# Turning the routed experts' activations by transposing transfers instead of on TensorE

**Trace summary.** One profiled execution on the slowest core, in us unless ns is written; L12 is line 12 of the kernel. 1 busy time (PEld: TensorE's weight loads), 2 busy tenths in 40 slices (PEclk: granted clock), 3 DMA queues, 4 the chain that ended last, 5 costly groups with the idle time before them and its releaser, 6 DMA issues.

```text
span 779.5 us, 19034 instructions
## 1 busy us (share of the span) xinstructions
PE 680.9 (87%) x5965; PEld 460.6 (59%) x5966; DVE 511.0 (66%) x1130; ACT 438.4 (56%) x837; POOL 341.0 (44%) x338
## 2 busy tenths in 40 slices
PE   3589999999998579989999999999998999557885
PEld 2457767767765435554666666665556899334443
DVE  6878888887885884542232333324777888878885
ACT  3467887888787534434555555553343433047774
POOL 3046655656667017700334344415750566214341
PEclk9779999999999578999999999999999999759998
DMA  6633434333430004421354555536652450000001
GB/s 190 209 99 104 128 116 127 103 113 121 110 107 3 22 19 149 149 64 34 115 169 153 176 155 165 168 113 207 234 170 72 143 188 1 0 2 15 27 27 42
DMA packets 76116, 83.99 MB, mean 108 GB/s; under 512 B 28578, under 2 KB 61218, under 8 KB 76068
## 3 DMA queue, kind: packets, MB, share of 16 engines
q1 hardware_dynamic: 72996, 74.98, 31.5%
q0 software_dynamic: 3072, 8.39, 3.1%
HBM read 43.90 MB, written 29.10 MB: 94 GB/s over the span
## 4 chain that ended last, share of the span: by engine, by line
PE 58%; DVE 20%; issue 9%; ACT 7%; DMA 2%; DVEq 1%; POOL 1%; ACTq 1%; PEldq 0%; POOLq 0%; PEld 0%; SPq 0%
PE ps L1636 6%; PE ps L1637 6%; PE ps L1638 6%; PE ps L1686 5%; PE ps L1755 5%; PE ps L1688 4%; PE ps L1687 4%; DVE smax L1150 2%; PE ps L1756 2%; PE ps L1698 2%; PE ps L1563 2%; PE ps L1578 2%; PE ps L1565 2%; PE ps L1579 2%; PE ps L1543 2%
## 5 line engine op out<-in xcount | busy, mean ns | idle before, releaser
L731 POOL TENSOR_TENSOR plo<-probs,phi 128x512 f16<-128x512 f32 x96 | 116.1, 1218 | 85.0 <-ACT probs L883 84.3
L1276 DVE SCALAR_TENSOR_TENSOR act<-ps,sil 128x512 f32<-128x512 f32 x71 | 49.0, 690 | 126.1 <-ACT sil L919 126.1
L919 ACT ACTIVATE sil<-ps 128x512 f32<-128x512 f32 x71 | 42.3, 596 | 100.1 <-PE ps L1688 56.3
L880 ACT ACTIVATE phi<-ps 128x512 f16<-128x512 f32 x128 | 77.5, 606 | 35.9 <-PE ps L1579 33.1
L773 POOL TENSOR_TENSOR kvs<-wstage 128x512 f32<-128x512 f32 x32 | 42.1, 1317 | 119.9 <-DMA wstage<-in_keys 79.6
L1150 DVE TENSOR_REDUCE smax<-ps 128x4 f32<-128x512 f32 x128 | 85.8, 681 | 7.8 <-PE ps L1565 7.6
L925 ACT ACTIVATE ahi<-act 128x512 f16<-128x512 f32 x71 | 44.7, 630 | 61.9 <-DVE act L1276 61.9
L883 ACT ACTIVATE probs<-ps 128x512 f32<-128x512 f32 x128 | 77.2, 603 | 1.7 <-POOL plo L731 1.7
L1280 DVE TENSOR_TENSOR alo<-act,ahi 128x512 f16<-128x512 f32 x71 | 49.4, 696 | 43.0 <-ACT ahi L925 43.0
L1686 PE MATMUL ps<-whi,xsT 128*128 x156 | 59.8, 384 | 4.1 <-issue 3.5
L1563 PE MATMUL ps<-mqk,c 128*128 128x512 f16 x128 | 50.5, 395 | 14.8 <-issue 8.0
(11 more groups left out here) (250 smaller groups left out, 2014.7 us busy)
## 6 DMA issues: line engine op xcount, KB each, us to landing
wstage<-in_experts SPq DMA_DIRECT2D x32, 384.0 KB, 3.2
kv_rows<-kvs SPq DMA_DIRECT2D x32, 384.0 KB, 2.5
kv<-kv_rows SPq DMA_DIRECT2D x16, 768.0 KB, 4.4
y_rows<-ys SPq DMA_DIRECT2D x39, 128.0 KB, 1.7
x_rows<-zeros SPq DMA_DIRECT2D x7, 640.0 KB, 4.9
wstage<-in_experts SPq DMA_DIRECT2D x16, 192.0 KB, 2.4
ctxT<-in_ctxT SPq DMA_DIRECT2D x8, 256.0 KB, 2.7
qst<-qhi SPq DMA_DIRECT2D x16, 128.0 KB
```

The source lines that it names most:

```text
L731: pool.tensor_tensor(plo[:, tr % 4, :], probs[:, tr % 2, :], phi[:, tr % 4, :], ALU.subtract).then_inc(plo_ready[0], 1)
L880: a.activation(phi[:, tr % 4, :], ps[:, 2 + tr % 2, :], ACT.Exp, scale=SCALE)
```

**Starting point.**

| what | before |
|---|---|
| time, median of 3 runs | 782.79 us (781.07 to 783.29) |
| the profiled execution: time, span | 781.39 us, 779.5 us |
| busy in the span: TensorE, VectorE, ScalarE, GpSimd | 87%, 66%, 56%, 44% |
| 440 to 480 us (in the routed loop): TensorE, ScalarE busy | 40.00 us, 22.04 us |
| granted clock of TensorE, 440 to 480 us | 1.00 |
| share of the 16 DMA engines, 440 to 480 us | 0.53, at 164 GB/s |
| copy of a turned block to `actT` by ScalarE | 1.01 us each, 39 times |
| issue of a plain transfer on SyncE's queue in the loop | 0.33 to 0.36 us |

**Computes.**

```python
flat_idx = top_indices.reshape(-1)
sorted_pos = jnp.argsort(flat_idx, stable=True)
permuted = x[sorted_pos // TOPK]
...
for e in range(E):
    mask = (expert_ids == e)[:, None]
    f1 = permuted * mask @ w1[e]          # 256 -> 2 x 512
    g, u = jnp.split(f1, 2, axis=-1)
    act = jax.nn.silu(g) * u
    out = out + jnp.where(mask, act @ w2[e], 0.0)   # 512 -> 256
...
shared = jax.nn.silu(x @ w_gate) * (x @ w_up) @ w_down
return (combined + shared).reshape(b, s, h)
```

**Change tried.** The 8 transposes on TensorE and the copy by ScalarE go. SyncE issues two transposing transfers for each block, from `ahi` and from `alo` straight to `actT`, after the block's row load in the same queue. The plain transfers of the loop (stores of `ys`, loads of keys, stores of products) are issued by ScalarE. Down of a block waits for the landing of both transfers. The function `alone` waits on a semaphore with a value held in a register, after a wait that is always met.

```diff
+            def turn_half(n, u, half):
+                src, ready = ((ahi, ahi_ready), (alo, alo_ready))[half]
+                alone(sp, ready, n + (U_ROUTED + 1))
+                sp.dma_start(actT[u][:, half, :].rearrange("p (c r) -> p c r", c=INTER // P), src[u][:], transpose=True).then_inc(act_turned[u], 16)
...
             def rows_step(n, nr):
                 if nr + 2 < BLK:
                     next_rows(n + 2, nr % 2)
-                if 0 <= nr - 2 < BLK:
-                    store_rows(n - 2, nr % 2)
-                m, mr = n - (KV_LAG + 2), nr - (KV_LAG + 2)
-                if 0 <= mr < CHUNKS:
-                    store_products(m, mr % 2)
-                    if mr + 2 < CHUNKS:
-                        load_keys(m + 2, mr % 2)
...
+                if nr < BLK:
+                    if nr >= 2:
+                        alone(sp, y_done, n + (U_ROUTED - 1))
+                    for half in range(2):
+                        turn_half(n, nr % 2, half)
...
-            def act_out(n, u):
-                a.wait_ge(at_full, n + 1)
-                a.activation(actT[u][:].rearrange("p h i -> p (h i)"), ps[:, 5, :].bitcast(F16), ACT.Copy).then_inc(at_ready, 1)
...
             def routed_step(n, nr):
                 u = nr % 2
                 if nr < BLK:
                     expert_act(n + U_ROUTED, u)
-                if nr < BLK:
-                    expert_hi(n + U_ROUTED, u, False)
-                if 0 <= nr - 1 < BLK:
-                    act_out(n - 1, 1 - u)
+                    expert_hi(n + U_ROUTED, u, False, n * 16 - 16 * u if nr >= 2 else None)
                 if 0 <= nr - 2 < BLK:
                     y_out(n - 2, u, nr - 2)
-
-            routed_loop(a, routed_step)
+                    store_y(n - 2, u)
+                m, mr = n - KV_AT, nr - KV_AT
+                if 0 <= mr < CHUNKS:
+                    store_products(m, mr % 2)
+                    if mr + 2 < CHUNKS:
+                        load_keys(m + 2, mr % 2)
...
-            def turn_act(n, u, nr):
-                if nr >= 1:
-                    alone(pe, at_ready, n)
-                pe.wait_ge(alo_ready, n + (U_ROUTED + 1))
-                for half, src in enumerate((ahi, alo)):
-                    for ic in range(INTER // P):
-                        at_i = half * INTER + ic * P
-                        mm = pe.transpose(ps[:, 5, :].bitcast(F16)[:, at_i:at_i + P], src[u][:, ic * P:(ic + 1) * P], ident16)
-                mm.then_inc(at_full, 1)
...
             def routed_down(n, u, off, nr):
                 if nr >= 2:
                     alone(pe, ys_ready, n - 1)
-                pe.wait_ge(at_ready, n + 1)
+                alone(pe, act_turned[u], n * 16 + (32 - 16 * u))
```

More of the change, by code:

```diff
@@ L53 @@
 KV_LAG = 3
+KV_AT = KV_LAG + 2
 F2 = 512
@@ L403, in build @@
             sem(n) for n in ("up_done", "sil_ready", "act_ready", "ahi_ready", "alo_ready", "y_done", "shared_added"))
-        at_full, at_ready = sem("at_full"), sem("at_ready")
+        act_turned = [sem(f"act_turned{i}") for i in range(2)]
         xs_loaded = [sem(f"xs_loaded{i}") for i in range(2)]
@@ L629, in load_rows @@
                 sp.dma_start(xsT[u][:], x_rows[bass.ds(n * P, P), :], transpose=True).then_inc(xs_loaded[u], 16)
-            def store_rows(n, u):
-                sp.wait_ge(ys_ready, n + 1)
-                sp.dma_start(y_rows[bass.ds(n * P, P), :], ys[u][:]).then_inc(y_stored[u], 16)
+            def turn_half(n, u, half):
+                src, ready = ((ahi, ahi_ready), (alo, alo_ready))[half]
+                alone(sp, ready, n + (U_ROUTED + 1))
+                sp.dma_start(actT[u][:, half, :].rearrange("p (c r) -> p c r", c=INTER // P), src[u][:], transpose=True).then_inc(act_turned[u], 16)
             sp.wait_ge(rows_scattered, 16 * TOPK * B)
@@ L641, in next_rows @@
                 load_rows(n, u)
[L643 to L648, removed]
             sp.wait_ge(late_lo, SHG * CH)
-            load_keys(0, 0)
-            load_keys(1, 1)
+            for u in range(2):
+                sp.dma_start(ks[u].rearrange("p b i -> p (b i)"), t["keys"][u]).then_inc(ks_loaded[u], 16)
             def rows_step(n, nr):
@@ L656, in rows_step @@
                     next_rows(n + 2, nr % 2)
-                if 0 <= nr - 2 < BLK:
-                    store_rows(n - 2, nr % 2)
-                m, mr = n - (KV_LAG + 2), nr - (KV_LAG + 2)
-                if 0 <= mr < CHUNKS:
-                    store_products(m, mr % 2)
-                    if mr + 2 < CHUNKS:
-                        load_keys(m + 2, mr % 2)
[L665 to L672, removed]
+                if nr < BLK:
[3 more added lines that the diff above has]
+                        turn_half(n, nr % 2, half)
+            routed_loop(sp, rows_step)
             sp.wait_ge(y_done, U_LATE)
@@ L919, in expert_act, with expert_hi @@
                 a.activation(sil[u][:], ps[:, 2 * u, :], ACT.Silu, scale=QUNIT).then_inc(sil_ready, 1)
-            def expert_hi(idx, u, freed):
+            def expert_hi(idx, u, freed, turned=None):
                 if freed:
                     a.wait_ge(y_done, idx - 1)
+                if turned is not None:
+                    alone(a, act_turned[u], turned)
                 a.wait_ge(act_ready, idx + 1)
@@ L952, in y_out, with store_y, load_keys, store_products @@
                 a.activation(ys[u][:], ps[:, 6 + u, 0:D], ACT.Copy).then_inc(ys_ready, 1)
+            def store_y(n, u):
+                a.wait_ge(ys_ready, n + 1)
+                a.dma_start(y_rows[bass.ds(n * P, P), :], ys[u][:]).then_inc(y_stored[u], 16)
+            def load_keys(m, u):
+                a.dma_start(ks[u].rearrange("p b i -> p (b i)"), t["keys"][bass.ds(m, 1)].rearrange("a p x -> p (a x)")).then_inc(ks_loaded[u], 16)
+            def store_products(m, u):
+                a.wait_ge(kvs_ready, m + 1)
+                a.dma_start(kv_rows[bass.ds(m, 1)].rearrange("a p x -> p (a x)"), kvs[u][:].rearrange("p b x -> p (b x)")).then_inc(kv_stored[u], 16)
             def routed_step(n, nr):
@@ L957, in routed_step @@
                     expert_act(n + U_ROUTED, u)
-                if nr < BLK:
-                    expert_hi(n + U_ROUTED, u, False)
-                if 0 <= nr - 1 < BLK:
-                    act_out(n - 1, 1 - u)
+                    expert_hi(n + U_ROUTED, u, False, n * 16 - 16 * u if nr >= 2 else None)
                 if 0 <= nr - 2 < BLK:
                     y_out(n - 2, u, nr - 2)
-            routed_loop(a, routed_step)
+                    store_y(n - 2, u)
[4 more added lines that the diff above has]
+                        load_keys(m + 2, mr % 2)
+            lo, hi = KV_AT, CHUNKS + KV_AT - 2
+            for n in range(lo):
+                routed_step(n, n)
+            with a.Fori(0, (hi - lo) // 2) as i:
+                for o in range(2):
+                    routed_step(2 * i + (lo + o), lo + o)
+            for n in range(hi, BLK + 2):
+                routed_step(n, n)
             with a.Fori(0, GROUPS - SHG) as i:
@@ L1722, in routed_step @@
                     routed_up(n, u, place(ahead[u]), nr)
-                if 0 <= nr - 1 < BLK:
-                    turn_act(n - 1, 1 - u, nr - 1)
                 if nr + 2 < BLK:
```

**Forecast.** SyncE's issuing was to replace TensorE as the limit at 4.27 us a block: 782.8 - 5 (loop gain) + 1.5 (loop's end) = 779 us. Predicted 778.5 us, range 765 to 798.

**Outcome.** The kernel now needs 1.5% more time.

| | before | after |
|---|---|---|
| time, median | 782.64 us | 793.82 us (792.22 to 795.81, 4 runs) |
| ratio to before, 95% interval | | 1.0147 (1.0118 to 1.0176) |
| span of the profiled execution | 779.5 us | 794.0 us |
| first up of the routed loop to first matmul of the shared expert after it | 351.84 to 528.61: 176.8 us | 351.92 to 539.81: 187.9 us |
| one block in steady state (from silu to silu, 365 to 520 us) | 4.41 us | 4.66 us |

The kernel became 1.5% slower, and the loop of the routed blocks alone has grown by 11.1 us, as much as the median.

What follows compares the result with a forecast made beforehand.

Steps and rivals of the forecast that it cites:

- TensorE is the limit before, and its transposes are worth 17.5 us: Routed loop: TensorE busy throughout at 4.41 us a block; without 8 transposes of 0.45 us, 3.96 us, gaining 39 x 0.45.
- SyncE's issuing is the new limit: Routed loop after the change: three transposing loads of 1.20 us per block occupy SyncE's queue, costing more than TensorE's 3.96 us.
- A block costs SyncE 4.27 us: Routed loop: 3.6 us of issues plus gaps of 0.2 to 0.25 us each; 37 x 0.14 = 5 us gained.
- The last blocks lose about 1.5 us at the loop's end: End of routed loop: the 2.7 us landing is uncovered there, losing about 1.5 us against transposes and copy.
- what follows the loop only shifts: After the routed loop: the later work was taken to shift with the loop's end, with no term of its own.
- The sum: Whole kernel: 782.8 - 5 + 1.5 = 779 us, with 778.5 us put down as the prediction.
- The landing is covered in the steady state: Routed loop: the 2.7 us landing is hidden, since down of a block comes two steps after its up.
- ScalarE stays far from the limit: Routed loop: ScalarE loses a 1.01 us copy and gets three plain issues of about 0.35 us, without becoming the limit.
- The rival, 4.8 us a block: Routed loop: SBUF-source issues or transfers in flight cost 1.4 us each, kernel about 798 us; chance of slower by over 0.3%: 0.34.

**Why the prediction was wrong.**

The forecast was 778.5 us, faster by 0.5%, in a range of 765 to 798 us; 793.8 us were measured, in the range but on the other side.

- **TensorE is the limit before, and its transposes are worth 17.5 us: right.** With plain transfers in place of the turning ones and the key products left out, a block took 3.90 us against 4.41 and the kernel 764.4 us against 781.8.
- **SyncE's issuing is the new limit: right, and it is the main cause of the slowdown.** SyncE issues three transposing transfers for each block, the row load and the two that turn the activations. The chain of waits from 440 to 480 us of the changed kernel lies on SyncE's queue alone. Three transposing issues and the gaps between them make 4.66 us, more than the 4.41 us that TensorE needed with its transposes in; over the loop this is 11.1 us. With the two added transfers made plain, at the same bytes, the kernel fell from 793.8 to 775.3 us.
- **A block costs SyncE 4.27 us: this is the step that failed, by its size.** I took three issues of 1.20 us, 3.60 together, and gaps that make up the rest, 0.67 us. Measured were issues of 3.88 us and gaps of 0.78 us, 4.66 us together. Both terms were too small, and the forecast gain of 0.14 us a block became a loss of 0.25. The issues stretch while the DMA engines are loaded (share 0.90 after, 0.53 before): with the stores of the key products cut to a sixteenth of their bytes the share was 0.65, the issues 3.66 us, and the kernel 8.5 us faster than the changed one. And the gap at SyncE's loop branch, once in two blocks, is 0.7 us and not 0.2: with SyncE's steps written out without a loop the kernel was 5.4 us faster than the changed one, at 788.5 us. The difference of 0.39 us a block between 4.27 and 4.66 is 14 us over 37 blocks, nearly all of the miss of 15 us.
- **The last blocks lose about 1.5 us at the loop's end: right, with 1.7 us.** From silu of the last block to the shared expert's first matmul it was 1.7 us more. That what follows the loop only shifts held for the work, but not for the clock: in the profiled execution after the change the granted clock was 0.51 for the first 6 us there, against 1.00 before, and the part behind the loop took 3.3 us more. The forecast had no term for it.
- **The sum.** Its terms give 779.3 us; the 778.5 us put down are 0.8 us less, without a reason given.
- **The landing is covered in the steady state: not tested alone.** It grew from 2.7 to 3.4 us for the rows, and TensorE did wait for the landed rows (14.6 us) and for the turned low parts `alo` (6.9 us); but as the chain runs through SyncE's issues without a break, these waits end late because the issues start late. Each turned part had been ready for 0.9 us or more when its issue began.
- **ScalarE stays far from the limit: wrong, though hidden in the result.** I traded a copy of 1.01 us against three plain issues of 0.35 us. But ScalarE takes its stream in order, and silu, with which its work on the next block begins, stands behind the issues and the gaps around them: with the plain issues moved to ScalarE and the transposes left on TensorE, 1.86 us passed from the copy of a result to the next silu, where ScalarE had had 1.24 us free on average. Silu started 1.2 us after its input was ready instead of 0.04, and the kernel took 799.4 us against 781.8, or 17.6 us more. With the turning transfers made plain the chain lies on ScalarE, at 4.25 us a block, not far below SyncE's 4.66; that kernel gained only 7.6 us of the 17.5. In the changed kernel itself silu starts 0.04 us after its input, so there this limit is hidden.
- **The rival, 4.8 us a block, as issues are slower when the source is SBUF or transfers hold each other up: half right.** The source made no difference (median 1.21 and 1.22 us from SBUF, 1.22 us from HBM). Loaded DMA engines did, by 0.2 to 0.3 us a block. With 798 us it came nearer to the measured time than the forecast did.

The Trainium skill says in "DMA: Bandwidth & Descriptors", section "Issuing engines are not separate DMA queues", that transfers started by several engines share the same 16 DMA engines, and that starting them from several engines saves only the time of initiating them, "which is usually small relative to the DMA itself". This case agrees with the first half: issues on one queue stretched when the other queue's stores loaded the engines (1.41 us on average for the low part's transfer, and 1.24 with those stores cut to a sixteenth). It does not agree with the second: a transposing issue takes 1.2 us of a landing of 2.7 us, and this time decided the kernel.

**What to carry to other kernels.**

Before an operation moves from a compute engine to transfers, add up the queue that issues them: each issue's duration, the gap ahead of it, and the branch of the loop that holds it, and compare the sum with the period that the loop is to reach. A sum within some tenths of a microsecond of the old limit is no safe gain: here load on the DMA engines stretched the issues by another 0.2 us a block. And do not read an engine's room from its busy share when transfers are added to it: write out its round in program order, with the gap at each issue, since the next block's first instruction sits behind them. Whether an engine's round is the limit shows in how late its first instruction starts after its input is ready: 0.04 us where ScalarE kept up, 1.2 to 1.9 us where it did not, though a releaser of another engine may be named beside it.

**What the runs showed of the hardware.**

- The issue of a transposing transfer got longer as the DMA engines were fuller. The mean issue of the `alo` transfer was 1.24 us at a share of 0.65, 1.41 at 0.90 and 1.58 at 0.95; at 0.53, in the kernel before, a row load took 1.20. The share alone does not fix it: with plain turns the row load averaged 1.36 us at 0.77, and without the key products 1.26 us at 0.45, both more than its 1.24 us at 0.90 in the changed kernel. What in the load does it, the runs do not tell.
- SyncE's loop costs time at its branch: the gap ahead of the row load was 0.7 us across the branch and 0.2 us inside the loop, and 0.05 us on average in the steps written out.
- Removing a gap gave back only part of it: 0.39 us less of gap before the row load came with 0.17 us more in one issue, while the share of the DMA engines went from 0.90 to 0.95.
- Where nothing else held it (plain turns, no key products), TensorE gained slightly more than its transposes' 0.45 us: 3.90 us a block against 4.41.
- On ScalarE a plain issue of 0.34 to 0.38 us came with a gap of 0.15 to 0.22 us ahead of it (medians over the loop, with the transposes left on TensorE). The profile counts neither issue nor gap as busy.
